# Making the scaled tap planes of a depthwise convolution on GpSimd instead of ScalarE, in one ring of six buffers

## The edit

`product` moves from ScalarE's list of calls to GpSimd's and becomes a `tensor_scalar` with two multiplications, by the tap and by 1.0. The two rings of three buffers become one ring of six over both images, and the 28 products and adds one list. In GpSimd's list a product stands between the adds: product 0, product 1, add 0, product 2, add 1, and so on, with the powers between them.

```diff
-N_ADD_BUF = 3
+N_ADD_BUF = 6
...
-ADDS = [add_order(n) for n in range(NB)]
+ADDS = add_order(0) + add_order(1)
...
-        tap_product = [[sb(f"tap_product{n}_{i}", [P, HW]) for i in range(N_ADD_BUF)] for n in range(NB)]
+        tap_product = [sb(f"tap_product{i}", [P, HW]) for i in range(N_ADD_BUF)]
...
+            def product(j):
+
+                n, name, k = ADDS[j]
+                tap = OUTER[k]
+                if j >= N_ADD_BUF:
+                    n_before, name_before, k_before = ADDS[j - N_ADD_BUF]
+                    pool.wait_ge(done[n_before]["added_" + name_before], 16 * (k_before + 1))
+                elif j == 0:
+                    pool.wait_ge(setup_out, N_SETUP_OUT)
+                for h in range(2):
+                    _, b, turn = slot(n, "conv_" + name, h)
+                    pool.wait_ge(emptied[n][b], turn + 1)
+                nc.gpsimd.tensor_scalar(rows3(tap_product[j % N_ADD_BUF][:]),
+                                        pad[name][:, tap // 3:tap // 3 + H, tap % 3:tap % 3 + W],
+                                        taps[:, COLUMN[name], tap:tap + 1], 1.0, ALU.mult, ALU.mult).then_inc(product_ready, 1)
+
+            def add_product(j):
+
+                n, name, k = ADDS[j]
+                pool.wait_ge(product_ready, j + 1)
                 if k:
                     pool.wait_ge(done[n]["added_" + name], 16 * k)
-                nc.gpsimd.dma_start(out=dw[n][name], in_=tap_product[n][j % N_ADD_BUF][:],
+                nc.gpsimd.dma_start(out=dw[n][name], in_=tap_product[j % N_ADD_BUF][:],
                                     accum_op=ALU.add).then_inc(done[n]["added_" + name], 16)
...
-            add_product(0, 0)
-            add_product(0, 1)
+            product(0)
+            product(1)
+            add_product(0)
+            product(2)
+            add_product(1)
             gn_pow(1, 1)
-            add_product(0, 2)
-            add_product(0, 3)
-            add_product(0, 4)
+            product(3)
+            add_product(2)
+            product(4)
+            add_product(3)
+            product(5)
+            add_product(4)
             ln_pow(0, 1, 0)
             ln_pow(0, 1, 1)
-            add_product(0, 5)
-            add_product(0, 6)
+            product(6)
+            add_product(5)
+            product(7)
+            add_product(6)
...
+            product(27)
+            add_product(26)
+            add_product(27)
             ln_pow(1, 0, 0)
...
-            def product(n, j):
-
-                name, k = ADDS[n][j]
-                tap = OUTER[k]
-                if j >= N_ADD_BUF:
-                    name_before, k_before = ADDS[n][j - N_ADD_BUF]
-                    act.wait_ge(done[n]["added_" + name_before], 16 * (k_before + 1))
-                for h in range(2):
-                    _, b, turn = slot(n, "conv_" + name, h)
-                    act.wait_ge(emptied[n][b], turn + 1)
-                nc.scalar.activation(rows3(tap_product[n][j % N_ADD_BUF][:]),
-                                     pad[name][:, tap // 3:tap // 3 + H, tap % 3:tap % 3 + W], ACT.Copy,
-                                     scale=taps[:, COLUMN[name], tap:tap + 1]).then_inc(done[n]["product"], 1)
```

More of the change, by code:

```diff
@@ L66, in add_order @@
         for k in range(max(N_ADDED[n][c] for c in pair)):
-            order += [(c, k) for c in pair if k < N_ADDED[n][c]]
+            order += [(n, c, k) for c in pair if k < N_ADDED[n][c]]
     return order
-ADDS = [add_order(n) for n in range(NB)]
+ADDS = add_order(0) + add_order(1)
 ROUNDS = [(0, 0), (1, 0), (0, 1), (1, 1)]
@@ L106 @@
         "ln_stats0", "ln_stats1", "ln_aggr0", "ln_aggr1", "ln_eps0", "ln_eps1", "ln_rstd0", "ln_rstd1", "ln_bias0",
-        "ln_bias1", "xln_hi_ready", "product", "kprod", "kmax", "kexp", "krec", "qmax", "qexp", "qsum", "qrec", "qmul",
+        "ln_bias1", "xln_hi_ready", "kprod", "kmax", "kexp", "krec", "qmax", "qexp", "qsum", "qrec", "qmul",
         "result", "stored"]
@@ L197, in build @@
         blank, ident_ready, consts, pads_clear = sem("blank"), sem("ident_ready"), sem("consts"), sem("pads_clear")
-        masked = sem("masked")
+        masked, product_ready = sem("masked"), sem("product_ready")
         convT_rounded, convT_ready = sem("convT_rounded"), sem("convT_ready")
@@ L299, in diagonals @@
                     nc.gpsimd.tensor_scalar(diag_hi[name][:, tap, :], ident[:], w, None, ALU.mult).then_inc(diag_rounded, 1)
-            def add_product(n, j):
-                name, k = ADDS[n][j]
-                pool.wait_ge(done[n]["product"], j + 1)
+            def product(j):
[15 more added lines that the diff above has]
+                pool.wait_ge(product_ready, j + 1)
                 if k:
                     pool.wait_ge(done[n]["added_" + name], 16 * k)
-                nc.gpsimd.dma_start(out=dw[n][name], in_=tap_product[n][j % N_ADD_BUF][:],
+                nc.gpsimd.dma_start(out=dw[n][name], in_=tap_product[j % N_ADD_BUF][:],
                                     accum_op=ALU.add).then_inc(done[n]["added_" + name], 16)
@@ L330, in _ @@
             ln_pow(0, 1, 0)
             ln_pow(0, 1, 1)
-            add_product(0, 5)
-            add_product(0, 6)
[L334 to L354, removed]
+            product(6)
+            add_product(5)
+            product(7)
+            add_product(6)
+            product(8)
+            add_product(7)
+            product(9)
+            add_product(8)
+            product(10)
+            add_product(9)
@@ new lines, in _ @@
+            product(11)
+            add_product(10)
+            product(12)
+            add_product(11)
+            product(13)
+            add_product(12)
+            product(14)
+            add_product(13)
+            product(15)
+            add_product(14)
+            product(16)
+            add_product(15)
+            product(17)
+            add_product(16)
+            product(18)
+            add_product(17)
+            product(19)
+            add_product(18)
+            product(20)
@@ L355, in _ @@
+            add_product(19)
+            product(21)
+            add_product(20)
+            product(22)
+            add_product(21)
+            product(23)
+            add_product(22)
+            product(24)
+            add_product(23)
+            product(25)
+            add_product(24)
+            product(26)
+            add_product(25)
+            product(27)
+            add_product(26)
+            add_product(27)
             ln_pow(1, 0, 0)
@@ L370, in setup_columns @@
             def setup_columns():
-                diagonal = tap_product[0][0][:].rearrange("p (i k) -> p i k", k=P)
+                diagonal = tap_product[0][:].rearrange("p (i k) -> p i k", k=P)
                 dve.wait_ge(ident_ready, 1)
@@ L1030, in _ @@
             conv_out(0, "q1", 1)
-            product(0, 0)
             conv_out(0, "k0", 0)
             conv_out(0, "k0", 1)
-            product(0, 1)
             k_last_tap(0, 0)
@@ L1040, in _ @@
             conv_out(0, "v1", 0)
-            product(0, 2)
             conv_out(0, "v1", 1)
@@ L1044, in _ @@
             normalise(1, 1, 1)
-            product(0, 3)
             normalise(1, 1, 2)
             normalise(1, 1, 3)
-            product(0, 4)
             conv_out(0, "v0", 0)
-            product(0, 5)
             conv_out(0, "v0", 1)
             layer_norm(0, 1, 0)
-            product(0, 6)
             layer_norm(0, 1, 1)
-            product(0, 7)
             xln_out(1, 0)
@@ L1059, in _ @@
             layer_norm(0, 1, 3)
-            product(0, 8)
             dw_out(0, "v1", 0)
-            product(0, 9)
             xln_out(1, 2)
@@ L1068, in _ @@
             conv_out(1, "q0", 1)
-            product(1, 0)
             conv_out(1, "q1", 0)
@@ L1072, in _ @@
             dw_out(0, "v1", 1)
-            product(1, 1)
             q_exp(0, 1)
-            product(1, 2)
             conv_out(1, "k0", 0)
@@ L1078, in _ @@
             q_exp(0, 3)
-            product(1, 3)
             conv_out(1, "k0", 1)
-            product(1, 4)
             conv_out(1, "k1", 0)
-            product(1, 5)
             conv_out(1, "k1", 1)
@@ L1087, in _ @@
             q_out(0, 0)
-            product(1, 6)
             q_out(0, 1)
-            product(1, 7)
             k_exp(0, 0)
-            product(1, 8)
             k_exp(0, 1)
-            product(1, 9)
             conv_out(1, "v0", 0)
-            product(1, 10)
             kT_out(0, 0)
@@ L1099, in _ @@
             q_out(0, 2)
-            product(1, 11)
             conv_out(1, "v0", 1)
-            product(1, 12)
             dw_out(1, "v1", 0)
@@ L1105, in _ @@
             dw_out(1, "v1", 1)
-            product(1, 13)
             q_exp(1, 0)
-            product(1, 14)
             q_exp(1, 1)
@@ L1111, in _ @@
             kT_out(0, 3)
-            product(1, 15)
             vT_out(0, "v0", 0)
@@ L1117, in _ @@
             q_exp(1, 2)
-            product(1, 16)
```

(1 more changed line is left out.)

## The computation

```python
def _L1_conv_ref(fmap, g_norm, wq1, wq_dw, wk1, wk_dw, wv1, wv_dw, w_out, g_out):
    x = chan_ln(fmap, g_norm)
    q = dwconv3(conv1x1(x, wq1), wq_dw)     # 1x1, then 3x3 depthwise, zero padding
    k = dwconv3(conv1x1(x, wk1), wk_dw)
    v = dwconv3(conv1x1(x, wv1), wv_dw)
    q, k, v = map(to_bhnc, (q, k, v))       # 8 heads of 32
    q = jax.nn.softmax(q, axis=-1) * SCALE
    k = jax.nn.softmax(k, axis=-2)
    context = jnp.einsum('bnd,bne->bde', k, v)
    out = jnp.einsum('bnd,bde->bne', q, context)
    ...
    out = jax.nn.silu(out)
    out = conv1x1(out, w_out)
    return chan_ln(out, g_out)

x = x + _L0_conv_ref(_gn(x), ...)
x = x + _L1_conv_ref(_gn(x), ...)
```

## Baseline

| | |
|---|---|
| time, median of 3 runs | 211.46 us (210.82 to 212.5) |
| span of the profiled execution, slowest core | 208.9 us (8 cores: 206.2 to 208.9) |
| PE, TensorE matmul, busy | 178.8 us (86%) |
| DVE, VectorE, busy | 152.5 us (73%) |
| ACT, ScalarE, busy | 124.6 us (60%) |
| POOL, GpSimd, busy | 52.9 us (25%) |
| the chain that ended last, by what it passes through | DMA 39%, PE 31%, DVE 19%, issue 4%, POOL 3%, ACT 2% |
| accumulating DMAs | 28, of 512 KB each, 14.68 MB in 4032 packets |
| ACT's idle time before a product, waiting for an add to free a buffer, 60 to 180 us | 8.4 us |

### Profiler output for the unedited kernel

One profiled execution on the slowest core, in us unless ns is written; L12 is line 12 of the kernel. 1 busy time (PEld: TensorE's weight loads), 2 busy tenths in 40 slices (PEclk: granted clock), 3 DMA queues, 4 the chain that ended last, 5 costly groups with the idle time before them and its releaser, 6 DMA issues.

```text
span 208.9 us, 2688 instructions; the slowest of 8 cores (206.2 to 208.9 us)
## 1 busy us (share of the span) xinstructions
PE 178.8 (86%) x872; PEld 138.7 (66%) x872; DVE 152.5 (73%) x310; ACT 124.6 (60%) x197; POOL 52.9 (25%) x69
## 2 busy tenths in 40 slices
PE   6669999999999999999788858987668999499951
PEld 2258998488976666878576536765548687487850
DVE  0538643758997998999799794498885997832792
ACT  2004382010455799997879489698789778464240
POOL 8508640000300214363115024133221110101110
PEclk9957999999999999999999999999975999879985
DMA  6992000000000371958545999989995552001017
GB/s 155 258 304 93 3 0 2 0 0 3 0 0 0 64 133 21 187 104 154 110 90 103 201 188 190 197 168 188 190 188 102 103 112 38 0 3 52 0 50 301
DMA packets 6349, 21.18 MB, mean 101 GB/s; under 512 B 832, under 2 KB 832, under 8 KB 6208
## 3 DMA queue, kind: packets, MB, share of 16 engines
q0 software_dynamic: 4032, 14.68, 37.3%
q1 hardware_dynamic: 2304, 6.33, 9.6%
HBM read 4.23 MB, written 2.10 MB: 30 GB/s over the span
## 4 chain that ended last, share of the span: by engine, by line
DMA 39%; PE 31%; DVE 19%; issue 4%; POOL 3%; ACT 2%; SPq 1%; POOLq 0%; DVEq 0%; ACTq 0%
DMA plane_t<-tap_product 18%; DMA plane_g<-tap_product 8%; DVE plane_q L583 8%; DMA plane_q<-tap_product 8%; PE bank L1158 5%; DMA wmid<-in_w_mid 5%; PE bank L1241 4%; PE bank L1304 4%; PE bank L1399 3%; PE bank L1421 2%; DVE plane_t L583 2%; DVE ln_stats L508 2%; PE bank L1173 2%; PE bank L1286 2%; PE bank L1275 2%
## 5 line engine op out<-in xcount | busy, mean ns | idle before, releaser
L583 DVE SCALAR_TENSOR_TENSOR plane_q<-pad_q,params,plane_q 128x1024 f32<-128x1024 f32 x25 | 31.2, 1281 | 4.8 <-DMA plane_q<-tap_product 3.3
L1329 PE MATMUL bank<-plane_h_f32r,convT_hi 128*128 128x512 f32 x48 | 21.3, 444 | 5.5 <-issue 3.5
L583 DVE SCALAR_TENSOR_TENSOR plane_g<-pad_k,params,plane_g 128x1024 f32<-128x1024 f32 x15 | 18.9, 1278 | 0.4 <-DMA plane_g<-tap_product 0.4
L1329 PE MATMUL bank<-plane_h_f32r,convT_lo 128*128 128x512 f32 x48 | 19.0, 396 | 0.0
L1329 PE MATMUL bank<-plane_l_f32r,convT_hi 128*128 128x512 f32 x48 | 18.9, 395 | 0.0
L286 POOL TENSOR_TENSOR ln_rstd<-ln_var,minus_half 128x4 f32<-128x4 f32 x8 | 9.1, 1135 | 34.6 <-DVE ln_var L518 34.6
L307 POOL DMA_DIRECT2D plane_g<-tap_product x13 | 11.3, 869 | 23.2 <-DMA plane_g<-tap_product 13.9
L949 ACT ACTIVATE tap_product<-pad_k,params 128x1024 f32<-128x1024 f32 x13 | 15.0, 1153 | 3.5 <-DMA plane_q<-tap_product 2.2
L398 DVE BATCH_NORM_STATS2 gn_stats<-x 128x6 f32<-128x512 f32 x12 | 7.9, 685 | 10.9 <-DMA x<-in_x 10.8
L1345 PE MATMUL bank<-pad_hi_v,diag_hi_v 128*128 128x512 f32 x36 | 15.1, 419 | 0.2 <-DVE pad_lo_v L589 0.2
L1329 PEld LDWEIGHTS bank<-plane_h_f32r,convT_hi 128*128 128x128 f32 x48 | 9.0, 188 | 9.0 <-issue 7.5
(11 more groups left out here) (141 smaller groups left out, 414.3 us busy)
## 6 DMA issues: line engine op xcount, KB each, us to landing
plane_g<-tap_product POOLq DMA_DIRECT2D x13, 512.0 KB, 5.1
plane_t<-tap_product POOLq DMA_DIRECT2D x8, 512.0 KB, 4.6
plane_q<-tap_product POOLq DMA_DIRECT2D x7, 512.0 KB, 5.2
x<-in_x SPq DMA_DIRECT2D x4, 512.0 KB, 8.4
result<-x SPq DMA_DIRECT2D x8, 256.0 KB, 2.4
wmid<-in_w_mid SPq DMA_DIRECT2D x1, 1028.0 KB, 10.2
conv_raw<-in_w_conv SPq DMA_DIRECT2D x1, 768.0 KB, 13.4
woutT<-in_w_outT SPq DMA_DIRECT2D x1, 256.0 KB, 13.3
```

The lines of the kernel that those rows point to most:

```text
L583: nc.vector.scalar_tensor_tensor(acc, seen, taps[:, COLUMN[name], tap:tap + 1], acc, ALU.mult, ALU.add).then_inc(done[n]["tap_" + name], 1)
L1329: last = mm(bank[:], w[:, k, col:col + P], half(v, k, h), start=i == 0, stop=i == len(parts) - 1)
```

## A guess before measuring

The prediction took 60 to 175 us to be bound first by VectorE, then by the accumulating DMAs. Terms of +4.5, +2, +3.5, +3 and -1 summed to +12: 223.5 us, with 8 chances in 10 between 213 and 237.

## Timing with the edit

Slower: a run takes 6.1% more time than it did.

| | before | after |
|---|---|---|
| time, median | 211.93 us (4 runs) | 224.34 us (223.66 to 225.03, 4 runs) |
| ratio to before, 95% interval | | 1.061 (1.055 to 1.067), slower |
| span of the slowest core | 208.9 us | 222.0 us (8 cores: 215.9 to 222.0) |

A forecast was written before the change was run, and what follows sets the result against it.

The forecast's parts named there:

- The first add stands behind the second product: Image 0's start: add goes from 69.94 to about 74.7 us, VectorE's q1 tap at 74.85 us waits for it; +4.5 us.
- Products hold up a full VectorE: Before the v0 adds: three or four products hold up VectorE's taps while it is full; +2 us.
- Two products ahead of the first v0 add: Image 0's v0 adds: two products stand ahead of the first, and the chain behind it moves whole; +3.5 us.
- The fourteen adds of q and k of image 1 slow down: Adds 2.8 us apart: GpSimd needs 1.9 + 0.86 = 2.8 us for each, plus waits for VectorE; +3 us.
- -1 given back by ScalarE: Over the whole sum: ScalarE, freed of the products, gives back 1 us.
- its first three terms: First add behind the second product +4.5, products holding up VectorE +2, two products ahead of the first v0 add +3.5 us.
- the four v0 adds: Image 0's v0 plane, from 94.23 us: four adds into one plane, read as 5.05 us apart.

## Review

### Why the prediction was right, and where two of its terms were not

The number held: 223.5 us forecast, 224.34 measured. The main cause of the measured outcome is image 0's ten products on GpSimd: they stand in GpSimd's list ahead of the adds and of the norm's powers at a time when VectorE is busy without a break, and everything behind the first v0 add moves with them. With only these ten on GpSimd and image 1's eighteen on ScalarE the kernel took 222.96 us against 212.1 before; with only the eighteen it took 215.06, and with all products on ScalarE and only the ring of buffers changed 215.38 against 212.76. So the ten cost some 8 us beyond the ring (9.3 by the difference between the full change and the eighteen alone), and the eighteen next to nothing: 0.3 us beyond the ring, 1.4 us when they are added to the ten. TensorE's clock near the end differed between these kernels, so the split is good to a microsecond or two; but the last add, which lies ahead of most of that, says the same. It went out at 167.7 us before, 169.3 with the ring alone, 170.6 with the eighteen, 176.9 with the ten and 178.1 with the full change (medians of the eight cores).

Point by point:

- **The first add stands behind the second product: forecast +4.5 us, measured +5.1, right.** It was forecast to go out at 74.7 us and went at 75.07 in place of 69.94; the tap of VectorE that needs it began at 80.00 in place of 74.85 us, after 3.1 us of waiting. With this one add moved ahead of the second product the kernel took 220.09 us in place of 224.34. The tap then came 3.0 us earlier and not 5.4, by the medians of the cores, since VectorE itself was late by then from taps stretched beside products.
- **Products hold up a full VectorE: forecast +2, right in size.** From that tap to the end of the second power of image 0's norm, which GpSimd computes ahead of the v0 products, the stretch grew by 1.7 us. Two taps in it stood beside a product and took 2.16 and 2.08 us in place of 1.28, which is that 1.7 us. With each product replaced by a memset, which reads nothing, all taps were back at 1.28 us, but the stretch was still 1.2 to 1.5 us longer than before: VectorE now waited longer for the group norm's power (1.16 us in place of 0.61 on one core) and for TensorE (0.58 us). So the size was right, and most of it would have been lost without the contention too. The Trainium skill, page "SBUF — State Buffer", section "Who interferes with whom", says that a VectorE instruction with two SBUF inputs contends with a GpSimd instruction that reads SBUF and not with one that only writes it; the two runs agree with it, 1.608 us a q tap on average beside products and 1.281 beside memsets.
- **Contention is not the main cause.** VectorE's busy time rose by 13.5 us, but the kernel with memsets in place of the products was only 1.9 us faster than the changed one (2.8 when each is set against the kernel before that ran beside it), and its last add came only 1.4 of 10.4 us earlier. Most of the stretched taps lie where the DMAs set the pace. But they used up VectorE's slack: it stood idle before the last four v0 taps for 1.2 to 2.8 us in the kernel before and for 0 to 0.6 us in the changed one. What their removal would be worth behind the last add at an equal clock stays open, since TensorE's clock near the end was lower in the memset kernel.
- **Two products ahead of the first v0 add: forecast +3.5, measured +2.9.** The two took 1.45 us each; 1.9 was estimated, and the shortest product on this core took 1.11 us, one that began just ahead of a tap (85.00 us, the tap at 85.03). The Trainium skill, page "GPSIMD Engine Reference", section "Engine selection", calls an elementwise operation with one input roughly line rate on GpSimd; a VectorE tap of the same size takes 1.28 us and the product took 1.11 to 1.45 here, so the trace agrees.
- **The fourteen adds of q and k of image 1 slow down: forecast +3 us, with -1 given back by ScalarE. This step failed.** From the first of the fourteen adds to the last it took 38.3 us before and 37.0 after. From the first v0 add of image 0 to the last add of all the chain got 0.9 us shorter on the slowest cores and 0.4 us longer by the medians of the eight, not 2 longer. The forecast set 1.9 + 0.86 us of GpSimd against adds 2.8 us apart; before, they were 2.95 us apart. Most products here took 1.4 to 1.8 us and were made while a DMA was in flight, and GpSimd still stood idle for 0.1 to 2.8 us ahead of nine of the fourteen adds. The term was mis-sized by some 3 us.
- **The end behind the last add was not in the sum, and grew by 4.3 us.** On cores 2 and 3 TensorE ran at a granted clock of 0.81 from about 172 us to 216 and 219 us, between its two levels (0.50 is 1.2 GHz, 1.00 is 2.4 GHz), where five of the others had 1.00 up to 210 us and one fell to 0.50 for 3.4 us; the last add to the end took 42.7 and 43.9 us there, 37.9 to 40.0 on the six others, and 39.4 to 39.9 on all cores before. The chain that ended last on these two cores runs through TensorE alone from 174 to 186 us and does not pass through the last add. The time is that of the slowest core, so such a pair sets it. The kernel that changes only the ring shows 0.81 without any product on GpSimd: on four cores, and it was 2.6 us slower by the medians. Its four other cores ended at 207.5 to 211.9 us, against 206.2 to 208.9 before, with longer stretches at 0.50, so 0.81 is only a part of those 2.6 us. Why the ring changes the clock was not settled; it frees ScalarE of waits for buffers (8.4 us before, none with the ring), which shifts TensorE's work, and that is only argued.

So the two missed terms, 3 us too much and 4.3 us left out, nearly cancelled. The forecast was right through its first three terms; that it came within 1 us is luck. One reading in it was off as well, without bearing on the sum: the four v0 adds were said to be 5.05 us apart, and the first of these gaps was 7.1 us.

A second attempt at the order shows what the contention can still do. With the first add ahead and two more products moved, no core ran at 0.81, the last add came 3.4 us earlier than in the changed kernel (median 174.7 against 178.1 us), and the time was 223.54 us all the same: on four cores ten taps of VectorE in a row took 21.1 to 23.0 us, on the other four 17.1 to 17.9, and the first four ended last. TensorE, which waits behind these taps, also had the lower clock there, 0.66 to 0.83 from 150 to 180 us against 0.89 to 0.94.

### What to carry to other kernels

Work moved onto an engine that issues DMAs costs by where it stands in that engine's list, not by how much it is: ask of every issue and every small operation behind it which of them the critical path awaits, and let them pass first. Ten of these products cost some 8 us, eighteen others about 1. And an engine with free time is not free to read memory beside another one: count what it does to its neighbour, and compare that with the neighbour's idle time ahead of the next thing that is waited for (1.2 to 2.8 us here before the last v0 taps, all but used up by the change).

### What the runs showed of the hardware that was not expected

- With a product beside it, a VectorE tap does not only wait for one product: ten in a row, 12.1 us without products beside them, took 17 us on some cores and 21 to 23 us on others of the same run, with the same two lists (the kernel with the first add and two products moved).
